# Scores from 32 or 64 partition rows instead of 128 in five attention layers of a decoder

### Which function is being tuned?

```python
scores = einsum('bhqd,bhkd->bhqk', q, k) * scale
attn = softmax(scores, axis=-1)
out = einsum('bhqk,bhkd->bhqd', attn, v)
```

### What does the change do?

In the constructor of the attention's description, `strips` becomes true for heads of 32 and 64 rows, that is for 1, 4, 7, 9 and 10:

```diff
         self.wide = dh == 16 and not normed
-        self.strips = False
+        self.strips = dh >= 32
         self.VW = 2 * dh
```

### Where does the old version spend its time?

How to read it: one execution, slowest core, us unless ns; L and a number is a source line. 1 busy time by engine, 2 the same in 40 slices (tenths; PEclk the granted TensorE clock), 3 DMA queues, 4 the chain that set the end, 5 groups by cost and what they waited for, 6 DMA issues and landing times. The chain is left out here.

```text
span 3886.2 us, 50151 instructions
## 1 busy us (share of the span) xinstructions
PE 3400.7 (88%) x16860; PEld 2207.6 (57%) x16860; DVE 1802.5 (46%) x4484; ACT 1444.9 (37%) x4768; POOL 335.1 (9%) x731
## 2 busy tenths in 40 slices
PE   7999967777999996789999999899999999972994
PEld 4556645555666664455557666664566665651663
DVE  5665574444444554446545444426444554543002
ACT  4555523333443542336554443400333443420110
POOL 1000000000000100000000000000000100113003
PEclk9999988888999997569999999999999999985997
DMA  1000000000000000010000000130000000023112
GB/s 46 0 0 17 8 22 39 0 0 10 8 4 4 4 0 14 0 45 1 0 26 1 4 4 4 66 129 0 24 0 0 0 2 9 4 100 122 54 54 76
DMA packets 18572, 87.51 MB, mean 23 GB/s; under 512 B 2286, under 2 KB 10701, under 8 KB 15040
## 3 DMA queue, kind: packets, MB, share of 16 engines
q1 hardware_dynamic: 15424, 79.03, 5.4%
q0 software_dynamic: 3072, 7.50, 0.7%
HBM read 72.74 MB, written 14.68 MB: 22 GB/s over the span
## 5 line engine op out<-in xcount | busy, mean ns | idle before, releaser
L756 ACT ACTIVATE Pb<-ps,nm 128x256 f32<-128x256 f32 (+1 forms) x1664 | 725.1, 448 | 763.4 <-DVE nm L1040 640.9
L851 PE MATMUL ps<-work 128*128 128x256 f32 (+3 forms) x3328 | 637.3, 375 | 0.0
L1040 DVE TENSOR_REDUCE nm<-ps 128x2 f32<-128x512 f32 (+1 forms) x896 | 536.9, 629 | 154.0 <-PE ps L851 148.9
L851 PEld LDWEIGHTS ps<-work 128*128 128x128 f32 (+1 forms) x3328 | 459.3, 194 | 122.4 <-issue 45.9
L867 PE MATMUL ps<-ident,Pb 128*128 128x128 f32 x2944 | 433.7, 282 | 37.9 <-ACT PT L765 19.2
L906 PE MATMUL ps<-PT,work 128*64 128x256 f32 (+3 forms) x3328 | 422.2, 374 | 2.0
L867 PEld LDWEIGHTS ps<-ident,Pb 128*128 128x128 f32 x2944 | 338.6, 143 | 136.8 <-ACT Pb L756 57.9
L808 PE MATMUL ps<-hT,arena 128*128 128x512 f32 (+1 forms) x576 | 279.2, 644 | 71.5 <-PEq L201 69.2
L756 ACT ACTIVATION_READ_ACCUMULATOR Pb<-ps,nm 128x1 f32 x1664 | 337.5, 203 | 0.0
L1077 DVE TENSOR_TENSOR work<-ob,ps 128x256 f32<-128x256 f32 (+1 forms) x288 | 119.2, 414 | 375.4 <-ACT ob L773 358.4
L906 PEld LDWEIGHTS ps<-PT,work 128*64 128x64 f32 (+1 forms) x3328 | 189.7, 125 | 148.5 <-issue 81.4
(11 more groups left out here) (247 smaller groups left out, 3640.1 us busy)
## 6 DMA issues: line engine op xcount, KB each, us to landing
work<-moe SPq DMA_DIRECT2D x10, 2048.0 KB, 27.6
arena<-moe SPq DMA_DIRECT2D x6, 2048.0 KB, 14.0
arena<-w SPq DMA_DIRECT2D x2, 4224.0 KB, 13.0
cT<-ctxT SPq DMA_DIRECT2D x16, 384.0 KB, 3.4
arena<-w SPq DMA_DIRECT2D x1, 4096.0 KB, 13.9
xb<-work SPq DMA_DIRECT2D x2, 2048.0 KB, 9.1
Pb<-xb SPq DMA_DIRECT2D x8, 512.0 KB, 4.7
arena<-w SPq DMA_DIRECT2D x2, 1282.0 KB, 5.6
```

The costliest lines, as they stand in the source:

```text
L756: nc.scalar.activation(k.Pb[:, s % 2, m, 0:keys], k.ps[:, 2 * (s % 2) + j, q * S:q * S + keys], ACT.Exp, bias=k.nm[:, s, m:m + 1], accum_o ...
L851: i = nc.tensor.matmul(bank[:, q * S:q * S + keys], k.QT[r, qh, a * L.TB + q * P:a * L.TB + (q + 1) * P], KT[r, c, a * L.TB:a * L.TB + key ...
L1040: nc.vector.tensor_reduce(k.nm[:, s, 2 * j:2 * j + L.nt], src, AX.X, ALU.max, negate=True).then_inc(k.negmax_ready, 1)
```

### How fast was the old version?

| | before |
|---|---|
| median of the runs | 3881.53 us |
| profiled execution, its time | 3887.97 us |
| its span | 3886.2 us |
| TensorE matmul busy | 3400.7 us (88%) |
| VectorE busy | 1802.5 us (46%) |
| ScalarE busy | 1444.9 us (37%) |
| GpSimd busy | 335.1 us (9%) |
| mean granted TensorE clock | 0.921 |
| scores matmuls, L851 | 637.3 us busy, 3328 records |

### What happened to the run time?

The kernel needs nearly the same time, 0.29% more.

The change makes the kernel slower by 0.3%: 3894.3 us (median of 20 runs, 3878.4 to 3899.9) against 3882.4 us (median of 20 runs, 3877.5 to 3887.2), a ratio of 1.0029 with a 95% interval of 1.0023 to 1.0036. The profiled execution took 3891.75 us, only 3.8 us more than the profiled one of before (3887.97 us).

The account below looks back on a forecast made before the run. It took TensorE as filled in attention 4, with a second loop through VectorE and ScalarE nearly as long. Gains of 19, 14 and 18 us, together about 50 us, gave 3832 us, range 3790 to 3868 us.

Parts of the forecast that it names:

- the circle: Layer 4 step: VectorE multiplication, ScalarE copy, maxima and exponentials waiting on each other, expected to set 3.86 us after the change.
- the gains in layer 1 and at the ends of the pipeline: Two gains: 19 us from layer 1's 32 steps, 18 us from steps filling the pipeline or holding the output projection.
- The scores' time on TensorE: In each step of layer 4, scores hold TensorE 1.07 instead of 1.73 us, as in attention 6: 0.66 us less.
- TensorE's whole need: In a layer 4 step after the change, TensorE at about 3.33 of 3.86 us, the rest idle.
- The term of layer 1: Attention 1 multiplies only every second step, so its 32 steps give nearly all, 0.6 us each, 19 us.
- The plain steps of layers 4, 7 and 10: About 110 of their 160 steps hold no other VectorE work and give 0.13 us each, 14 us.
- Steps that fill the pipeline or hold the output projection: Set by TensorE in any layer: about 1.1 us gained a pair, for 16 pairs, 18 us.
- The step that turned the sign: TensorE's clock drop through idle time, set against a stretch busy 8.48 of 10 us at granted clock 1.00; slower 0.08.
- the falling clock: TensorE idle some 14% of a step; 37 of 224 steps at half clock cost 100 us, giving 3930 us; slower 0.08.

### Why was the prediction wrong?

The kernel became 0.3% slower (3882.4 to 3894.3 us), where 1.3% faster was forecast (3832 us, from 50 us of gain). The layers that change run once for each of four pairs of the batch, a projection and then 8 or 16 steps of two heads. The main cause has two parts. First, the matmuls that the change shortens set the step only by a little: in layers 4 and 7 (16 heads of 64 rows) a step fell only from 3.99 to 3.84 us, because multiplication (VectorE), maxima (VectorE), exponentials and copies (ScalarE), and the next multiplication form a circle of 3.84 us in which no scores stand. With half of the scores left out and no strips the step was 3.84 us too; with the multiplication moved out of the circle it was 3.48 us, and the strips were then worth 56.5 us (3924.4 us without, 3867.9 us with them). Second, TensorE's granted clock fell, from 0.922 to 0.912 on average over the runs, and that took more than the steps gave: a pair of layer 4 takes 121.73 us where it begins at the full clock, against 122.76 us before, but 123.43 us where about 3.4 us at its start are at 1.2 GHz. In the two profiled executions the layers that change took 1813.6 us after and 1807.1 us before: some 12 us less by shorter steps, some 18 us more by the clock. So these steps of the prediction failed: the gains in layer 1 and at the ends of the pipeline, 37 of the 50 us, which came to some 5 us, and the clock, whose fall stood in the sum at nothing.

Point by point:

- The scores' time on TensorE, 1.73 to 1.07 us a step, was right; strips of 64 rows take what strips of 32 take. TensorE's whole need was put at 3.33 us and is 3.48 us: with the multiplication moved out of the circle, where TensorE is busy throughout, the transposes after the scores hold it for 1.03 instead of 0.97 us and those of the denominators, ahead of the scores, for 0.37 instead of 0.27 us. The Trainium skill says on its page TensorEngine Tiling (Array Packing), section Tiling Modes, that a change of the tiling mode drains TensorE. The extra time, some 0.15 us, stands at just the changes between 64 and 128 rows, and agrees with it; no run here separates a drain from another cause.
- The circle was seen, and its length put at 3.86 us; it is 3.84 us. The Trainium skill, on the same page, section Performance Considerations, warns that tiling speeds up TensorE but not the emptying of PSUM, and that after a fourfold speedup the copy may become the bottleneck. This trace agrees at a factor of 1.62: the circle is made of VectorE's and ScalarE's reads from PSUM.
- The term of layer 1 (8 heads of 32 rows) failed: 0.6 us for each of 32 steps, 19 us, was counted there because it multiplies in every second step only. Five of its eight steps carry VectorE's normalization for the next pair, which stands in the same order ahead of the maxima. Two such steps take 7.00 us before and 6.99 us after; at the full clock a pair gains 1.2 us, 5 us in all.
- The plain steps of layers 4, 7 and 10 were put at 110 steps of 0.13 us, 14 us. A pair of 4 or 7 has six such steps of 0.15 us, 7 us in all. Layer 10 has eight steps of which five carry the normalization, and gains nothing (65.26 and 65.28 us).
- Steps that fill the pipeline or hold the output projection were put at 1.1 us a pair, 18 us. In layer 4 the output projection gave 0.44 us (9.59 to 9.15 us between two multiplications), but at the start of the pipeline 0.33 us were lost (52.20 to 52.53 us from the end of the pair ahead to the first multiplication, at the full clock), so 0.1 us a pair are left. The causal layer, with the same 9.09 us at its output projection, lost 0.2 us in the step behind it (4.17 to 4.40 us). So the term came to about nothing, and the three together to some 12 us instead of 50.
- The step that turned the sign: the falling clock was named as the way to end slower, and set aside because one stretch of another layer, busy for 8.48 of 10 us, stood at the full clock. One stretch is no rule for what 16 such steps and the gap behind them do. In layers 4, 7 and 9 the clock fell not within the steps, where it would have made each of them longer, but at the start of the next pair's projection: in seven of nine pairs, against one of nine before. In layer 1 it fell within the steps too. So its price was mis-sized as well: not 100 us but, by an estimate at 2.3 us for 0.001 of mean clock, some 23 us for the fall from 0.922 to 0.912. Less 12 us of shorter steps that is 11 us, beside 11.9 us measured. That it fits so well is in part luck: for the two profiled executions (0.921 and 0.912) the same sum gives 9 us, and they differ by 3.8 us.

That the clock costs this much is shown inside one kernel: with strips and small idle-filling matmuls, the runs at 0.920 to 0.921 took 3877 us, below the kernel before at 0.921 (3884 to 3888 us), and those at 0.913 to 0.914 took 3890 to 3893 us, with the same instructions; the changed kernel itself took 3878.4 us in its one run at 0.918. But those executions differ also where the change does nothing, so they don't show that filling cures the loss: the one that was profiled, at 0.918, had as many pair starts at 1.2 GHz as without filling. That strips are not needed for the fall is shown by the run that left out half of the scores (0.913), and by the kernel without strips whose multiplication was moved (0.915 to 0.919): there TensorE was full in the plain steps and waited 1.38 and 0.67 us ahead of the output projections, and five of six pairs of layers 4 and 7 began at 1.2 GHz. So waits of TensorE went with the fall in every kernel, but which of them bring it about, whether strips add to it, and why it comes in some executions only, stays open.

### What carries over to other kernels?

An engine that is busy throughout is not yet what a shorter instruction on it will shorten: follow the circle of the other engines through one step first, with its in-order waits, and price the change by the difference between the step and that circle (here 3.99 and 3.84 us), step by step for every kind of step. Cut that circle in the same change, or the time that is freed becomes idle time. And where TensorE gets idle time, count with its clock in the stage behind, which here cost more than the shorter steps gave (some 18 us against 12 in the profiled executions).

### What did the runs show of the hardware?

- After the change TensorE is granted 1.2 GHz at the start of the projection in seven of nine later pairs of layers 4, 7 and 9, behind 16 steps in which it had waits; before, in one of nine. The gap between the pairs is the same (2.12 to 2.13 us before the first Q projection), and two pairs behind the same steps with waits begin at 2.4 GHz, so neither the gap nor the steps alone decide it. Each such stretch cost 1.70 us where TensorE set the time, and nothing in a stage set by others: a pair of layer 10 with one in its steps took 65.29 us, one without 65.28 us.
- Executions of one kernel (strips, with the sized filling) fall into groups by the mean clock: 3877 us at 0.920 to 0.921 and 3892 us at 0.913 to 0.914.
- Two float32 matmuls of 64 rows and two of the other 64 rows, 256 columns each, hold TensorE for 1.07 us, four of 128 rows for 1.73 us: a factor of 1.62, the same as with strips of 32 rows in this order.
